# Routed expert outputs: weighted before they are stored, and added by accumulating scatters

### What is the reference?

```python
def reference(x, w_qkv, w_o, gate_w, gate_up_proj, down_proj):   # x: 4 x 2048 x 256, fp32
    xn = _layernorm(x, axis=-1)
    return x + attention(xn, w_qkv, w_o) + ffn(xn, gate_w, gate_up_proj, down_proj)

# attention: 16 heads of 16, causal softmax of q @ k^T / 16, times v, then @ w_o
# ffn: 8 experts (256 -> 2 x 256 -> 256), each token goes to its top 2:
routing_weights = softmax(hidden @ gate_w.T)
topk_weights, topk_indices = top_k(routing_weights, 2)
topk_weights = topk_weights / (sum(topk_weights) + 1e-9)
expert_outputs[t, e] = (silu(gate) * up) @ down_proj[e]
out[t] = sum over the two experts e of expert_outputs[t, e] * weight[t, e]
```

### What was edited?

The routing weight of a pair goes into `slot_d` as a third word beside the token number, and the scatter target is now the token alone. ScalarE scales each half of the output tile, while it copies it out of PSUM, by a scale of one value for each slot. The two rows of a token are added by the DMA: `y_d` has one row a token, the scatter has `compute_op=ALU.add`, and each tile's scatter waits until that of the tile before has landed. `y_d` is set to zero at the start of attention, by 16 stores of 512 KB from a zeroed tile. The combine loads one row a token and adds a block in one instruction. Padding slots keep a token number past the bound and so move nothing.

```diff
         w_o_loaded = sem("w_o_loaded")
+        ZERO_COLS = 1024
+        ZERO_PARTS = TOK * D // P // ZERO_COLS
+        zeros = sb("zeros", [P, ZERO_COLS])
+        zeros_made = sem("zeros_made")
+        y_zeroed = sem("y_zeroed")
         chunk_loaded = [sem(f"chunk_loaded{u}") for u in range(2)]
...
             load_chunk(sp, gate_up, down, 0, 0, stage[0], chunk_loaded[0])
+            sp.wait_ge(zeros_made, 1)
+            for n in range(ZERO_PARTS):
+                sp.dma_start(y_d.rearrange("(p n) d -> p (n d)", p=P)[:, n * ZERO_COLS:(n + 1) * ZERO_COLS], zeros[:, :]
+                             ).then_inc(y_zeroed, 16)
             for kind, n in before_first():
...
             sp.wait_ge(w_o_loaded, 16)
+            sp.wait_ge(y_zeroed, 16 * ZERO_PARTS)
...
+            nc.gpsimd.memset(zeros[:, :], 0.0).then_inc(zeros_made, 1)
             for kind, n in before_first():
...
             nc.gpsimd.iota(tokens[:, :, :, 0], [[P, NT], [0, 2]], base=0, channel_multiplier=1).then_inc(made, 1)
-            nc.gpsimd.iota(tokens[:, :, :, 1], [[P, NT], [TOK, 2]], base=0, channel_multiplier=1).then_inc(made, 1)
-            nc.gpsimd.iota(pad[:, :, :], [[0, SLOT_COLS], [2 * TOK, 2]], base=0, channel_multiplier=0).then_inc(made, 1)
+            nc.gpsimd.iota(tokens[:, :, :, 1], [[P, NT], [0, 2]], base=0, channel_multiplier=1).then_inc(made, 1)
+            nc.gpsimd.iota(pad[:, :, :], [[0, SLOT_COLS], [TOK, SLOT_WORDS]], base=0, channel_multiplier=0).then_inc(made, 1)
             pool.wait_ge(made, 3)
...
             for r in range(2):
-                link(V.tensor_tensor(weights[:, r, :], tk[r][:, :], inv[:, :], ALU.mult))
+                link(V.tensor_tensor(tokens[:, :, r, 2].bitcast(F32), tk[r][:, :], inv[:, :], ALU.mult))
...
             def scatter(n):
+                if n:
+                    wait_alone(pool, scattered[(n - 1) % YR], 16 * HALVES * ((n - 1) // YR + 1), passed)
                 pool.wait_ge(y_copied, n + 1)
...
                     nc.gpsimd.indirect_dma_start(y_d, bass.IndirectOffsetOnAxis(idx[:, HALVES * n + h, 1:2].bitcast(U32), 0),
-                                                 y[n % YR][:, h, :], None, bounds_check=2 * TOK - 1,
-                                                 oob_is_err=False).then_inc(scattered[n % YR], 16)
+                                                 y[n % YR][:, h, :], None, bounds_check=TOK - 1, oob_is_err=False,
+                                                 compute_op=ALU.add).then_inc(scattered[n % YR], 16)
...
                     act.wait_ge(scattered[r % YR], 16 * HALVES * (2 * k + r // YR))
-                nc.scalar.activation(y[r % YR][:, :, :], pY[:, :, :], ACT.Copy, scale=ffn.y_scale[:, 0:1]).then_inc(y_copied, 1)
+                for h in range(HALVES):
+                    last = nc.scalar.activation(y[r % YR][:, h, :], pY[:, h, :], ACT.Copy,
+                                                scale=slot_scale[:, bass.ds(n * HALVES + h, 1)])
+                last.then_inc(y_copied, 1)
...
             x_copy(0, 0)
+            act.wait_ge(slot_scaled, 1)
             every_tile(act, step)
...
             dve.sem_inc(proj_added, FREE)
+            dve.wait_ge(idx_loaded, 16)
+            nc.vector.tensor_scalar(slot_scale[:, :], idx[:, :, 2].bitcast(F32), ffn.y_scale[:, 0:1], None, ALU.mult).then_inc(slot_scaled, 1)
             dve.wait_ge(sums_loaded, 16)
...
-def combine(nc, y_d, weights, acc, out):
+def combine(nc, y_d, acc, out):
     RB = 4
-    y_t = y_d.rearrange("(r n j p) d -> r n p j d", r=2, j=JT, p=P)
+    y_t = y_d.rearrange("(n j p) d -> n p j d", j=JT, p=P)
     out_t = out.rearrange("b (n j p) d -> (b n) p j d", j=JT, p=P)
...
-        ys = [[ctx.enter_context(nc.sbuf_tensor(f"ys{q}_{r}", [P, JT, D], F32)) for r in range(2)] for q in range(RB)]
+        ys = [ctx.enter_context(nc.sbuf_tensor(f"ys{q}", [P, JT, D], F32)) for q in range(RB)]
         y_loaded = [sem(f"y_loaded{q}") for q in range(RB)]
-        first_added = sem("first_added")
         added = sem("added")
...
                     sp.wait_ge(added, n - RB + 1)
-                for r in range(2):
-                    sp.dma_start(ys[q][r][:, :, :], y_t[r, bass.ds(n, 1)].squeeze(0)).then_inc(y_loaded[q], 16)
+                sp.dma_start(ys[q][:, :, :], y_t[bass.ds(n, 1)].squeeze(0)).then_inc(y_loaded[q], 16)
...
             def step(n, q, k):
-                dve.wait_ge(y_loaded[q], 32 * (k + 1))
-                for r in range(2):
-                    for j in range(JT):
-                        tile = acc[:, bass.ds(n * JT + j, 1), :].squeeze(1)
-                        last = nc.vector.scalar_tensor_tensor(tile, ys[q][r][:, j, :],
-                                                              weights[:, r, bass.ds(n * JT + j, 1)], tile,
-                                                              ALU.mult, ALU.add)
-                    if r == 0:
-                        last.then_inc(first_added, 1)
-                        dve.wait_ge(first_added, n + 1)
-                last.then_inc(added, 1)
+                dve.wait_ge(y_loaded[q], 16 * (k + 1))
+                tiles = acc[:, bass.ds(n * JT, JT), :]
+                nc.vector.tensor_tensor(tiles, ys[q][:, :, :], tiles, ALU.add).then_inc(added, 1)
...
     inv_d = nc.dram_tensor("inv_d", (HEADS, TOK), F32, kind="Internal").ap()
-    slot_d = nc.dram_tensor("slot_d", (SLOT_TILES * TS, 2), I32, kind="Internal").ap()
-    y_d = nc.dram_tensor("y_d", (2 * TOK, D), F32, kind="Internal").ap()
+    slot_d = nc.dram_tensor("slot_d", (SLOT_TILES * TS, SLOT_WORDS), I32, kind="Internal").ap()
+    y_d = nc.dram_tensor("y_d", (TOK, D), F32, kind="Internal").ap()
     with ExitStack() as ctx:
...
         ident = sb("ident", [P, P])
-        weights = sb("weights", [P, 2, TOK // P])
         tile_expert = sb("tile_expert", [1, SLOT_TILES], I32)
```

More of the change, by code:

```diff
@@ L42 @@
 SLOT_COLS = SLOT_TILES * TS // P
+SLOT_WORDS = 3
 XN_UNIT = 2.0 ** 10
@@ L596, in load_v_of, with attention @@
                       ).then_inc(loaded, 16)
-def attention(nc, ops, split_d, v_d, o_d, sums_d, slots, tokens, slot_d, ends, tile_expert, w_o, w_o_sb, gate_up, down, stage, ffn):
+def attention(nc, ops, split_d, v_d, y_d, o_d, sums_d, slots, tokens, slot_d, ends, tile_expert, w_o, w_o_sb, gate_up, down, stage, ffn):
     with ExitStack() as ctx:
@@ L626, in attention @@
         slot_now = [sb(f"slot_now{q}", [P, 1], I32) for q in range(SENDS)]
-        token_now = [sb(f"token_now{q}", [P, 2], I32) for q in range(SENDS)]
+        token_now = [sb(f"token_now{q}", [P, SLOT_WORDS], I32) for q in range(SENDS)]
         pS = [ps(f"pS{u}", [P, CH]) for u in range(PS_RING)]
@@ L1073, in _, with route @@
                     values(GROUPS - 1, 1, GROUPS // 2 - 1, s, x)
-def route(nc, logits, weights, slots, tokens, ends, slot_d, ops, split_d, v_d, ident, w_largest, ffn):
+def route(nc, logits, slots, tokens, ends, slot_d, ops, split_d, v_d, ident, w_largest, ffn):
     NT = TOK // P
@@ L1116, in route @@
         slot_c = sb("slot_c", [P, 2, NT], I32)
-        pad = sb("pad", [P, SLOT_COLS, 2], I32)
+        pad = sb("pad", [P, SLOT_COLS, SLOT_WORDS], I32)
         largest = sb("ffn_largest", [P, 2])
@@ L1295, in sem @@
             return ctx.enter_context(nc.semaphore(name))
-        idx = sb("idx", [P, SLOT_COLS, 2], I32)
+        idx = sb("idx", [P, SLOT_COLS, SLOT_WORDS], I32)
+        slot_scale = sb("slot_scale", [P, SLOT_COLS])
         xg = [sb(f"xg{r}", [P, HALVES, D]) for r in range(XG)]
@@ L1313, in experts @@
         idx_loaded = sem("idx_loaded")
+        slot_scaled = sem("slot_scaled")
         gathered = [sem(f"gathered{r}") for r in range(XG)]
@@ L1642, in program @@
             slots = sb1("slots", [P, TOK // P, 2], I32)
-            tokens = sb1("tokens", [P, TOK // P, 2, 2], I32)
+            tokens = sb1("tokens", [P, TOK // P, 2, SLOT_WORDS], I32)
             ends = sb1("ends", [P, EXPERTS])
@@ L1649, in program @@
                 layernorm_qkv(nc, x, w_qkv, gate_w, gate_up, down, xn_d, split_d, v_d, logits, ident, ident_h, ops, stage, w_largest)
-                route(nc, logits, weights, slots, tokens, ends, slot_d, ops, split_d, v_d, ident, w_largest, ffn)
-            attention(nc, ops, split_d, v_d, o_d, sums_d, slots, tokens, slot_d, ends, tile_expert,
+                route(nc, logits, slots, tokens, ends, slot_d, ops, split_d, v_d, ident, w_largest, ffn)
+            attention(nc, ops, split_d, v_d, y_d, o_d, sums_d, slots, tokens, slot_d, ends, tile_expert,
                       w_o, w_o_sb, gate_up, down, stage, ffn)
@@ L1654, in program @@
             experts(nc, xn_d, slot_d, tile_expert, ffn, y_d, ident_h, x, o_d, sums_d, inv_d, w_o_sb, acc)
-            combine(nc, y_d, weights, acc, out)
+            combine(nc, y_d, acc, out)
 _INS = ["L0_attn_x", "L0_attn_w_qkv", "L0_attn_w_o", "L0_ffn_gate_w", "L0_ffn_gate_up_proj", "L0_ffn_down_proj"]
```

### Where does the old version spend its time?

The page is one execution under the profiler, slowest core; times in us unless marked ns, Lnnn a source line. Parts: engine busy times, 40 slices in busy tenths (PEclk is TensorE's granted clock), DMA queues, the critical chain, the costliest instruction groups (busy, mean ns, idle before and its releaser), DMA issues. The chain is left out here.

```text
span 2322.4 us, 56146 instructions
## 1 busy us (share of the span) xinstructions
PE 1964.6 (85%) x20908; PEld 900.2 (39%) x20909; DVE 1651.5 (71%) x2078; ACT 1561.2 (67%) x3228; POOL 826.3 (36%) x1283
## 2 busy tenths in 40 slices
PE   5884799999999999999999999999968788888850
PEld 3552232333333333333333333333236666666640
DVE  6667888988988989988998899889512222232337
ACT  4662288888888888888888888888854333333420
POOL 4231132233242232332333323332436555555520
PEclk9997599999999999999999999999978998888985
DMA  5886303123033033033032131230032443344439
GB/s 184 274 285 153 44 10 52 20 39 52 9 48 52 7 52 52 7 52 48 12 52 42 18 52 26 34 52 4 12 108 85 126 122 120 121 124 121 125 104 353
DMA packets 266568, 189.07 MB, mean 81 GB/s; under 512 B 156005, under 2 KB 234350, under 8 KB 266352
## 3 DMA queue, kind: packets, MB, share of 16 engines
q1 hardware_dynamic: 239984, 141.91, 27.5%
q0 software_dynamic: 17920, 35.82, 5.2%
q10 hardware_dynamic: 8448, 8.39, 1.0%
HBM read 117.07 MB, written 70.53 MB: 81 GB/s over the span
## 5 line engine op out<-in xcount | busy, mean ns | idle before, releaser
L952 ACT ACTIVATE prob<-pS 128x512 f32<-128x512 f32 (+3 forms) x2560 | 1203.7, 534 | 208.6 <-PE pS L1009 169.2
L885 DVE TENSOR_REDUCE part_max<-pM 128x2 f32<-128x1024 f32 (+1 forms) x1024 | 1161.4, 1186 | 117.5 <-PE pM L981 94.3
L1030 PE MATMUL pO<-prob,v_op 128*32 128x256 f32 (+1 forms) x9216 | 713.9, 382 | 29.6 <-ACT oT_sb L931 29.4
L1009 PE MATMUL pS<-q_op,k_op 50*128 50x512 f16 (+3 forms) x2560 | 525.6, 357 | 37.7 <-ACT prob L952 33.0
L981 PE MATMUL pM<-k_op,q_op 48*128 48x512 f16 (+3 forms) x2560 | 485.2, 355 | 41.3 <-DVE part_max L885 27.7
L840 POOL TENSOR_SCALAR_AFFINE_SELECT prob<-prob 128x512 f32<-128x512 f32 x256 | 163.6, 639 | 601.3 <-ACT prob L952 600.3
L1009 PEld LDWEIGHTS pS<-q_op,k_op 50*128 50x128 f16 x2560 | 148.1, 93 | 542.2 <-ACT prob L952 472.2
L1030 PEld LDWEIGHTS pO<-prob,v_op 128*32 128x32 f32 x9216 | 183.8, 108 | 341.3 <-issue 177.4
L1510 PE MATMUL pGU<-xgT,w_gu 128*128 128x256 f16 x1728 | 233.3, 299 | 54.2 <-ACT xgT L1421 33.6
L1510 PEld LDWEIGHTS pGU<-xgT,w_gu 128*128 x1728 | 181.5, 107 | 107.5 <-issue 68.7
L1400 POOL DMA_INDIRECT y_d<-y,idx x144 | 146.6, 1018 | 186.8 <-ACT y L1427 154.9
(11 more groups left out here) (166 smaller groups left out, 1375.9 us busy)
## 6 DMA issues: line engine op xcount, KB each, us to landing
split_d<-parts SPq DMA_DIRECT2D x64, 256.0 KB, 4.7
ys<-y_d SPq DMA_DIRECT2D x32, 512.0 KB, 10.9
q_op<-split_d SPq DMA_DIRECT2D x96, 128.0 KB
k_op<-split_d SPq DMA_DIRECT2D x96, 128.0 KB
x_sb<-in_L_attn_x SPq DMA_DIRECT2D x16, 512.0 KB, 5.6
stage<-in_L_ffn_gate_up_proj SPq DMA_DIRECT2D x32, 256.0 KB, 3.7
xn_d<-xn_parts SPq DMA_DIRECT2D x16, 512.0 KB, 4.4
v_d<-v_sb SPq DMA_DIRECT2D x16, 512.0 KB, 3.2
```

What stands on the lines that cost most here:

```text
L885: nc.vector.tensor_reduce(part_max[c % 2][:, :, pairs[0], qt % QT, slot], pM[bank][:, :, 0:w], AX.X, ALU.max).then_inc(bank_read[bank], 1)
L952: nc.scalar.activation(prob[s % RING][:, h, w0:CH], pS[score_bank(GH * s + h)][:, w0:CH], ACT.Exp, scale=kappa).then_inc(exp_done, 1)
L1009: nc.tensor.matmul(pS[score_bank(GH * s + h)][:, w0:CH], k_op[u][rows, i, kt * P:(kt + 1) * P], q_op[u][rows, i, c * CH + w0:(c + 1) * CH] ...
L1030: last = nc.tensor.matmul(pO[h * VW:(h + 1) * VW, w0:w1], v_op[u][:, kt, h, :], prob[s % RING][:, h, w0:w1], start=kt == 0 and x == 0, sto ...
```

### How fast was the old version?

| | before |
|---|---|
| time, median of 3 runs | 2320.26 us |
| profiled execution | 2324.14 us |
| its span | 2322.4 us |
| TensorE busy | 1964.6 us (85%) |
| VectorE busy | 1651.5 us (71%) |
| ScalarE busy | 1561.2 us (67%) |
| GpSimd busy | 826.3 us (36%) |
| moved by DMA | 189.07 MB, mean 81 GB/s |
| read / written in HBM | 117.07 / 70.53 MB |

### What happened to the run time?

The kernel needs nearly the same time, 0.37% more.

The changed kernel took 2330.49 us (median of 25 runs, 2322.06 to 2336.09) where the kernel before took 2322.01 us (25 runs, 2310.84 to 2336.96): a ratio of 1.0037, with a 95% interval of 1.0026 to 1.0048. It is slower by 0.4%. The profiled execution took 2333.37 us, its span is 2331.3 us.

The account below looks back on a forecast made before the run. Each place was taken as bound differently: the combine by DMA, the zeroing's stretch by VectorE, the expert stage by GpSimd's ordered scatters, mostly hidden. The sum was 2320 - 22 + 1 + 4 = 2303 us, range 2293 to 2350.

Parts of the forecast that it names:

- The combine: Last stage, bound by DMA alone: one row read a token, not two, at the same rate; gives back 22 us.
- The zeroing: Stores of 8.4 MB at the start of attention, where DMA engines are little used and VectorE limits; costs 1 us.
- The halved copy of y: Expert stage: adds about 0.2 us a tile to ScalarE, busy only 38% there; 4 us together with the wait.
- the one on the expert stage: GpSimd's wait for the previous scatter: about 5 us to land unseen, hidden in most tiles; with the copy 4 us.
- The strongest way to the other side: Expert stage: an adding scatter takes 6 us, not under 5, adding 1 us on each of 72 tiles; end 2371 us.

### Why was the prediction wrong?

The forecast was 2303 us, in a range of 2293 to 2350, with 0.64 on faster. The time lies in the range, but the kernel got slower by 0.4% where it was to get 0.7% faster. That is clear of the noise of this measurement, but small: in the other measurements of this case the kernel before took 0.6% longer, 2335.6 and 2337.2 us.

The combine was right: it was to give back 22 us, as one row a token is read and not two at an unchanged DMA rate, and it gave back 26.1 (73.0 us before, 46.9 after).

The zeroing was right as far as its stage shows: 1 us was counted, and attention took no longer (1489.4 us before, 1488.1 after). The 16 stores do fill the DMA engines (share 0.93 between 230 and 250 us), but VectorE was the limit there (busy 17.8 of these 20 us). Attention began 2.3 us later than before, 230.6 against 228.3 us, and why is open.

The halved copy of y was put at 0.2 us a tile and priced together with the wait. Its two halves take 0.84 us and the copy in one piece 0.69; with the copy back in one piece, and the weights left out, the stage took 562.5 us in place of 565.7. It is at most a small part of the outcome.

The step that failed is the one on the expert stage. It said that a scatter has 5 us to land unseen, since GpSimd waited 2.15 us a tile for y and the two gathers take 2.8, and that this hides it in most tiles; with the copy it was put at 4 us for the stage. The stage grew by 34 us, from 531.7 to 565.7. Three things were wrong in it:

- The issue was taken as unchanged at 1.02 us. An adding scatter is issued in 1.59, which is 1.15 us more a tile and takes up more than half of the 2.15 us of slack. The dearer issue is no large loss by itself: without the wait the kernel with adding scatters was 53 us faster than the one with plain scatters (2256.9 and 2310.3 us), and with 0.6 us of filler put before each plain scatter and no wait it was 55 us faster than without the filler. But it is the adding scatters that make the wait dear: it costs 77.7 us of the stage with them and 12.6 us with plain ones.
- The landing was judged by an average. In about three tiles of four nothing is lost: GpSimd waits under half a microsecond there, and where no gather and no load runs beside it, an adding scatter lets its successor start 3.1 us after its issue has ended. The fourth tile meets the load of the next block for the projection, 1.5 MB issued at once, during which the DMA engines are at a share of 0.8 to 1.0; a pair of scatters whose issue had ended at 1944 us let the next one start only at 1951, and such a tile takes 10 to 11.5 us in place of 6.7.
- The end of the stage was not counted. GpSimd had fallen behind, the scatters of seven tiles were left after the last transposition (of three and a half in the kernel before), and no gather covered their landings: 45.6 us from there to the combine, where it had been 18.0.

The main cause of the outcome is this wait for the scatter of the tile before. It costs 77.7 us of the expert stage, which is more than the 26.1 us that the combine gave back and the 44 us by which adding scatters without a wait shorten the stage have together. 56.3 us of it lie before the last transposition, at the tiles whose scatter lands beside a block load, and 21.4 us behind it. ScalarE's 254 us without a free buffer for y follow from it and are not a loss of their own. Two runs show the cause. With the two experts' rows kept apart, so that the scatters add as before but need no order, the kernel took 2256.9 us (0.9654, interval 0.9625 to 0.9683) and the stage 488.0. With the order kept and only the block loads dealt out over four tiles it took 2277.5 us (0.9746, interval 0.9723 to 0.9770); up to the last transposition the stage took 466.6 us, where the changed kernel took 520.1 and the kernel without the order 463.8, and the end stayed at 46.2.

The wait can't simply be dropped: the page "DMA: Bandwidth & Descriptors" of the Trainium skill, in its rules for kernel authors, says that an accumulating DMA reads its destination and writes it later, so that another write in between is lost, and that one is to wait for the earlier DMA's semaphore. No run here tried it on shared rows.

The strongest way to the other side that the forecast named, an adding scatter of 6 us in every tile and an end at 2371 us, had the mechanism but not its distribution: the time was lost at one tile in four and at the stage's end.

What stays open: why the wait costs so much more with adding scatters. They are issued more slowly and take more of the DMA engines' time (a share of 0.58 in place of 0.40 between 1850 and 2190 us, at 116 and 120 GB/s), and no run separates the two. Open too is why a slower GpSimd makes the stage faster: a filler took 55 us off, and TensorE's idle time ahead of a tile's first matmuls fell from 89.3 to 67.5 us, but through which of the buffers or queues is not known. It was not tried how much the kernel before would gain from loads that are dealt out.

### What carries over to other kernels?

Slack in front of an ordered DMA has to be read tile by tile: find the tile in which it meets the largest burst of other transfers, and see what the wait costs there; an average over the stage hides it. Before giving a side queue a completion wait, deal the bursts beside it out over the period: here that took the kernel from 2330.5 to 2277.5 us (from 1.0037 to 0.9746 of the kernel before) at no cost in work. And look at the end of the stage, where nothing is left that covers the wait. Take the cost of an instruction's new mode from a run of it, not from the row of its old one.

### What did the runs show of the hardware?

- An indirect scatter of 128 rows of 1 KB takes GpSimd 1.59 us to issue when it adds, and 1.02 us when it writes; without an addition but with all else unchanged it was 1.03 us. The packets of GpSimd's queue grew from 17920 to 31744 and its share of the DMA engines from 5.2% to 9.7% of the span, at the same bytes (35.8 and 35.9 MB).
- With no other transfers beside it, an adding scatter of 256 rows lets its successor start 3.1 us after its issue has ended.
- A scatter of padding alone, which moves next to nothing, still lets its successor start only 2.0 us after its issue has ended.
- A busier GpSimd can make a kernel faster: 144 fills of 0.6 us took it from 2310.3 to 2255.7 us.
